# Attention phase: the weighted sums are turned and divided by VectorE in 32x32 blocks instead of by TensorE, and the packing jobs change places

## The chip, the cores and the metric

The kernel runs on one core of one Trainium2 chip. The metric is the device time of one execution in microseconds (us); three runs of the kernel before were timed, and one more was taken by the hardware profiler. The engines are TensorE (PE; its weight loads are PEld), VectorE (DVE), ScalarE (ACT), GpSimd (POOL) and SyncE (SP).

## The reference

32 sequences of 256 tokens with 128 features (8192 tokens) go through a half feed-forward block with 8 experts (two chosen per token, and a shared one), then attention with 16 heads of 8 features, then the same feed-forward block again. The change lies in the attention alone:

```
x = x + 0.5 * ffn(layernorm(x))
x = x + attn(layernorm(x))
x = x + 0.5 * ffn(layernorm(x))

attn(x): Q, K, V = x @ W_Q.T, x @ W_K.T, x @ W_V.T        # 16 heads of 8
         probs = softmax(causal(Q @ K.T / sqrt(8)))
         return (probs @ V, heads side by side) @ W_O.T
```

## The kernel before

The three phases run one after the other, each over 16 chunks of 512 tokens; x stays on the chip. A chunk of the attention phase (`attention_phase`) is two sequences b = 0, 1. A sequence is worked in four units j = 0 to 3. A unit (b, j) holds four heads, one in each of the four groups of 32 partitions that `q_pack` and `k_pack` have. So a chunk has eight units, written (0,0) to (0,3) and (1,0) to (1,3), and the loop body `turn` of each engine goes through them in that order. Nothing schedules at run time: the order on each engine is the order in which the code is written.

For each unit:

- `begin_scores` and `score_head` (L956, L966; three parts i = 0, 1, 2 in two PSUM banks) make the scores with queries on the partitions, and `maxima` (L1136) on VectorE takes their row maxima. This is done five units ahead (`unit_ahead`). Part i waits until the maxima of part i - 2 are taken, across units too.
- `head_t` (L998) makes the scores of the present unit with keys on the partitions, with the maxima already folded in; `exponents` (L1214) on ScalarE writes `probs`; `mask` (L1256) on GpSimd zeroes the upper triangle. In `both`, the L998 matmuls of the unit and the L966 matmuls of parts 0 and 1 of the unit ahead are issued side by side.
- `weigh` (L1038, sixteen matmuls) multiplies the masked `probs` of the unit before by `v_ones` (eight columns of V, one of ones, zeros up to 32) into `o_bank`: 32 rows for each group, of which nine carry data. `take_o` (L1220) on ScalarE copies the bank to `o_t` after each unit.

All else is jobs: each is some TensorE work into one of two PSUM banks, taken turn by turn, and then its taking by VectorE or ScalarE. A job waits until the one two before it in the list has been taken (`begin`, `job_at`). `PLACES` writes by hand in which unit, and at which of three places within it, each job stands; `SHIFT` says for which chunk. The jobs are x (turn of the normalised input, L882), q and k (projections, L870, taken by both engines at L1189 and L1098), Q and K with two digits (selection into the packs, L899; taken at L1103 by VectorE for Q00 and Q10, at L1193 for Q01 and Q11 and L1197 for all K by ScalarE), v (L870, L1200), m (the maxima turned, L937, and added to `q_pack`, L1108), o with two digits (the weighted sums turned, four 128x128 turns, L913; taken by a reciprocal L1113 and a product L1115 on VectorE), y (the quotients turned back, two turns, L922; split into a high and a low half at L1204 on ScalarE and L1121 on VectorE) and z (the output projection, L870, added to x at L1124).

Order on TensorE within a unit: `both`, jobs of place 0, `weigh` of the unit before, scores part 2 of the unit ahead, jobs of places 1 and 2. Order on VectorE: maxima 0 and 1, jobs of place 0, maxima 2, jobs of place 1, then in (1,1) the layer-norm statistics of a later chunk (`norm`, L76, L85) and in (1,2) its scaling (`scale`, L110), then jobs of place 2. ScalarE: exponents, jobs of place 0, `take_o`, jobs of places 1 and 2. GpSimd: the mask, and in (1,1) the root for the layer norm (L92, L94).

Unit ahead (0,0) needs Q01 and K01 taken, unit ahead (1,0) needs Q11 and K11 taken; these units are begun in `both` of (0,3) and of (1,3).

Of the kernel before, what the change touches and what calls it, by code (L numbers as in the profile page):

```python
# [12 lines left out]
P = 128  # L13
# [12 lines left out]
MAX_ROW = 3 * HEAD  # L26
SCALE = float(HEAD) ** -0.5
# [34 lines left out]
LN_STEPS = 2 * TILES  # L62

# [654 lines left out]
def select_heads(nc, consts, done):  # L718
# [35 lines left out]
SHIFT = {n: -2 if n == "x" else -1 if n in ("m00", "m01") or n[0] in "qkQKv" else 1 if n in ("o10", "o11", "y1", "z1")  # L754
         else 0 for n in JOBS}
# [22 lines left out]
def attention_phase(nc, x, consts, w, norms):  # L778

    with ExitStack() as ctx:  # L780
# [6 lines left out]
        def sem(name):  # L787
# [19 lines left out]
        o_t = [sb(f"o_t{s}", [P, UNITS, SEQ], F32) for s in range(2)]  # L807
        inv = sb("inv", [P, 2, UNITS, GROUPS], F32)
        y = sb("y", [P, 2, P], F32)
# [10 lines left out]
        xhi_done, qkhi_done, yhi_done, inv_done = (sem(n) for n in ("xhi_done", "qkhi_done", "yhi_done", "inv_done"))  # L820
        mask_begun = sem("mask_begun")
        scored, max_done = sem("scored"), sem("max_done")
        st_done, exp_done, masked, pv_done, o_done = (
            sem(n) for n in ("st_done", "exp_done", "masked", "pv_done", "o_done"))
# [20 lines left out]
        def packed(pack, name):  # L845

            b, half = int(name[1]), int(name[2])
            return pack[:, 2 * half:2 * half + 2, b * SEQ:(b + 1) * SEQ]

# [10 lines left out]
        def _(pe):  # L860
# [14 lines left out]
            def job(c, slot, name):  # L875
# [25 lines left out]
                elif kind == "v":  # L901
                    dst, done = begin(c, name)
                    for t in range(TILES):
                        tile = slice(t * P, (t + 1) * P)
                        last = product(dst[:, tile], ((xt_hi[:, tile], w_hi[:, 2, :]), (xt_hi[:, tile], w_lo[:, 2, :]),
                                                      (xt_lo[:, tile], w_hi[:, 2, :])))
                elif kind == "o":

                    b, t = int(name[1]), int(name[2])
                    pe.wait_ge(o_done, c * 2 * UNITS + (b + 1) * UNITS)  # L910
                    dst, done = begin(c, name)
                    for j in range(UNITS):
                        last = nc.tensor.transpose(dst[:, j * P:(j + 1) * P], o_t[b][:, j, t * P:(t + 1) * P],  # L913
                                                   ident[:, :])
                elif kind == "y":
                    b = int(name[1])

                    wait_taken(pe, c, f"o{b}0")
                    wait_taken(pe, c, f"o{b}1")
                    dst, done = begin(c, name)  # L920
                    for t in range(2):
                        last = nc.tensor.transpose(dst[:, t * P:(t + 1) * P], y[:, t, :], ident[:, :])  # L922
# [103 lines left out]
            def weigh(c, slot, b, j):  # L1026
# [6 lines left out]
                wait_count(pe, o_done, unit)  # L1033
                for t in range(2):
                    for g in range(GROUPS):
                        src = (probs[j % 2][:, g // 2, (g % 2) * SEQ:(g % 2 + 1) * SEQ] if t == 0
                               else probs[j % 2][:, 2, g * P:(g + 1) * P])
                        last = nc.tensor.matmul(o_bank[g * ROWS:(g + 1) * ROWS, t * P:SEQ],  # L1038
                                                v_ones[slot][:, 2 * b + t, GROUPS * g + j, :], src,
                                                start=(t == 0), stop=(t == 1), skip_group_check=True)  # L1040
# [23 lines left out]
            turn_jobs(job, -1, 1, JOBS[:-4])  # L1064
            for j in range(UNITS):
                scores(0, 0, 0, j)
            turn_jobs(job, -1, 1, JOBS[-4:])
# [6 lines left out]
        def _(dve):  # L1074
# [12 lines left out]
            def job(c, slot, name):  # L1087
# [21 lines left out]
                elif kind == "o":  # L1109

                    b, t = int(name[1]), int(name[2])
                    o = src[:, :].rearrange("p (j g r) -> p j g r", j=UNITS, r=ROWS)
                    nc.vector.reciprocal(inv[:, t, :, :], o[:, :, :, HEAD]).then_inc(inv_done, 1)  # L1113
                    dve.wait_ge(inv_done, c * 4 + 2 * b + t + 1)
                    last = nc.vector.tensor_tensor(y[:, t, :].rearrange("p (g j d) -> p j g d", j=UNITS, d=HEAD),  # L1115
                                                   o[:, :, :, 0:HEAD],
                                                   inv[:, t, :, :].unsqueeze(3).to_broadcast([P, UNITS, GROUPS, HEAD]),
                                                   ALU.mult)
                elif kind == "y":
                    dve.wait_ge(yhi_done, c * 2 + int(name[1]) + 1)  # L1120
                    last = nc.vector.tensor_tensor(yt_lo[:, :], src[:, 0:SEQ], yt_hi[:, :], ALU.subtract)  # L1121
# [4 lines left out]
                last.then_inc(done, 1)  # L1126

# [10 lines left out]
            def turn(c, slot):  # L1138
                for b in range(2):
                    for j in range(UNITS):  # L1140
# [4 lines left out]
                        turn_jobs(job, c, slot, places[0])  # L1145
                        if ahead:
                            maxima(ahead[0], *ahead[2:], parts=(2,))
                        turn_jobs(job, c, slot, places[1])
                        if b == 1 and j == 1:
                            norm(c + 2)  # L1150
                        if b == 1 and j == 2:
                            scale(c + 2)
                        turn_jobs(job, c, slot, places[2])


            for s in range(2):
                nc.vector.memset(neg_max[s][:, :, :, :, :].rearrange("p a b c d -> p (a b c d)"), 0.0)
                v = v_ones[s][:, :, :, :].rearrange("p t h r -> p (t h) r")
                nc.vector.memset(v[:, :, HEAD + 1:ROWS], 0.0)
                last = nc.vector.memset(v[:, :, HEAD:HEAD + 1], 1.0)  # L1160
            last.then_inc(buffers_set, 1)
            turn_jobs(job, -1, 1, JOBS[:-4])
# [3 lines left out]
            turn_jobs(job, -1, 1, JOBS[-4:])  # L1166
            maxima(0, 1, 0)
            run_chunks(turn)
            turn_jobs(job, CHUNKS, 0, JOBS)

        @block.scalar
        def _(act):
            def job(c, slot, name):
                kind = name[0]
                if kind in "moz" or (kind == "Q" and name[2] == "0"):
                    return
                if kind == "y":
                    b = int(name[1])
                    if b == 1:
                        wait_taken(act, c, "z0")  # L1180
                    elif not is_first(c):

                        wait_taken(act, c - 1, "z1")
# [15 lines left out]
                elif kind == "v":  # L1199
                    nc.scalar.activation(v_ones[slot][:, :, :, 0:HEAD],  # L1200
                                         src[:, :].rearrange("p (t h d) -> p t h d", t=TILES, d=HEAD),
                                         ACT.Copy).then_inc(done, 1)
                elif kind == "y":
                    nc.scalar.activation(yt_hi[:, :], src[:, 0:SEQ], ACT.Copy).then_inc(yhi_done, 1)  # L1204
# [36 lines left out]
            take_o(CHUNKS - 1, 1, UNITS - 1)  # L1241
# [3 lines left out]
        def _(pool):  # L1245
# [20 lines left out]
            run_chunks(turn)  # L1266

# [75 lines left out]
```

## Time and profile before

| | us |
|---|---|
| three runs | 1207.71, 1214.66, 1216.27; median 1214.66 |
| the profiled execution | 1208.36 |
| its span, first to last instruction | 1205.8 |
| attention phase, first to last of it, within the span | about 335 to 893 |
| one chunk of its steady part | 33.3 |

The profiled execution spends 2.6 us outside its span. Busy time over the whole span is PE 1106.7 (92%), DVE 1001.9 (83%), ACT 789.6 (65%) and POOL 562.8 (47%), but this mixes three phases. The middle phase is to be read by itself, chunk by chunk: it repeats with the same row times in every chunk. Times in a timeline are counted from the start of the span. A line number is that of the kernel before.

### The profile page before, as it was taken

The page shows a single profiled execution, that of the slowest core. Times are in us where ns is not written, and L with a number is a line of the kernel's source. Part 1 is how long each engine was busy: PE and PEld are TensorE (multiplying, and loading weights), DVE is VectorE, ACT ScalarE, POOL GpSimd, SP SyncE. Part 2 cuts the span into 40 slices and gives each one's busy share as a digit, 9 for nine tenths or more (in the row PEclk, how much of TensorE's full clock was granted, in tenths as well). Part 3 has the DMA queues.
Part 4 walks back from the last instruction along what each step waited for, and adds up shares of the span by engine and source line. Part 5 has one row for each costly group of instructions (what it writes and reads, how often), then busy time and mean ns, then how long its engine had stood idle before and what let it go on. Part 6 is the DMA issues. An engine that isn't in the chain of part 4 may idle for free. (4 is left out here: it accounts for less than half of the span.)

```text
span 1205.8 us, 31981 instructions
## 1 busy us (share of the span) xinstructions
PE 1106.7 (92%) x11588; PEld 683.5 (57%) x11588; DVE 1001.9 (83%) x2589; ACT 789.6 (65%) x1545; POOL 562.8 (47%) x722
## 2 busy tenths in 40 slices
PE   2899999999979989989999989989979999999998
PEld 1566666666525555555555555555545666666665
DVE  5889899898767888888888888888858898898985
ACT  4676767767526676676766766676646767666664
POOL 2566666666503233333333323333325666666655
PEclk9899999999968999999999999999988999999999
DMA  4442443432200000000000000000004434435333
GB/s 127 152 158 86 155 135 105 141 110 104 71 1 1 2 2 2 1 2 2 2 2 2 2 2 2 1 2 2 2 2 142 154 109 136 132 110 158 117 123 97
DMA packets 59865, 80.11 MB, mean 66 GB/s; under 512 B 5568, under 2 KB 26944, under 8 KB 59712
## 3 DMA queue, kind: packets, MB, share of 16 engines
q1 hardware_dynamic: 59712, 78.08, 20.5%
q8 instruction: 95, 1.56, 0.5%
q14 instruction: 58, 0.48, 0.1%
HBM read 73.34 MB, written 4.72 MB: 65 GB/s over the span
## 5 line engine op out<-in xcount | busy, mean ns | idle before, releaser
L696 POOL TENSOR_TENSOR h_lo<-h,h_hi 128x512 f16<-128x512 f32 x288 | 333.2, 1157 | 234.6 <-ACT h_hi L643 232.5
L1256 POOL TENSOR_SCALAR_AFFINE_SELECT probs_at<-probs_at 128x512 f32<-128x512 f32 x256 | 156.3, 634 | 343.9 <-ACT probs_at L1214 343.9
L1136 DVE TENSOR_REDUCE neg_max_at<-score_at 128x2 f16<-128x512 f32 (+1 forms) x384 | 253.9, 690 | 69.9 <-PE score_at L966 64.6
L1214 ACT ACTIVATE probs_at<-prob_at 128x512 f32<-128x512 f32 x384 | 201.7, 599 | 78.3 <-PE prob_at L998 76.4
L635 ACT ACTIVATE a<-a 128x512 f32<-128x512 f32 x256 | 149.0, 582 | 130.5 <-PE a L547 125.6
L435 DVE TENSOR_TENSOR prod<-a,gate_wide 128x512 f32<-128x512 f32 x256 | 175.9, 687 | 48.2 <-ACT a L635 46.6
L563 PE MATMUL y_b<-w_hi,h_hi 128*128 128x128 f16 x1152 | 208.2, 219 | 2.6 <-POOL h_lo L696 2.6
L563 PE MATMUL y_b<-w_lo,h_hi 128*128 128x128 f16 x1152 | 208.1, 219 | 0.0
L563 PE MATMUL y_b<-w_hi,h_lo 128*128 128x128 f16 x1152 | 208.0, 219 | 0.0
L643 ACT ACTIVATE h_hi<-h 128x512 f16<-128x512 f32 x288 | 179.5, 623 | 17.4 <-DVE h L445 16.7
L445 DVE TENSOR_TENSOR h<-prod,b 128x512 f32<-128x512 f32 x256 | 174.4, 681 | 5.3 <-issue 0.4
L956 PE MATMUL score_at<-causal,ident_b 128*128 128x256 bf16 (+1 forms) x384 | 109.2, 319 | 34.2 <-DVE neg_max_at L1136 16.2
L966 PE MATMUL score_at<-k_pack_at,q_pack_at 32*128 32x128 f16 (+1 forms) x1024 | 131.8, 248 | 0.0
L563 PEld LDWEIGHTS y_b<-w_hi,h_hi 128*128 128x128 f16 x1152 | 112.9, 98 | 29.7 <-issue 3.1
L563 PEld LDWEIGHTS y_b<-w_lo,h_hi 128*128 128x128 f16 x1152 | 112.9, 98 | 26.8
L563 PEld LDWEIGHTS y_b<-w_hi,h_lo 128*128 128x128 f16 x1152 | 112.8, 98 | 0.0
L1038 PE MATMUL o_at<-probs_at,v_ones_at 128*32 128x256 f32 (+1 forms) x2048 | 110.9, 334 | 1.7 <-POOL probs_at L1256 1.7
L547 PE MATMUL a<-xt_hi,w_hi 128*128 128x512 f16 x288 | 110.4, 383 | 0.4 <-DVE prod L435 0.4
L547 PE MATMUL a<-xt_hi,w_lo 128*128 128x512 f16 x288 | 110.4, 383 | 0.0
L547 PE MATMUL a<-xt_lo,w_hi 128*128 128x512 f16 x288 | 110.2, 383 | 0.0
L547 PE MATMUL b<-xt_hi,w_hi 128*128 128x512 f16 x288 | 109.9, 382 | 0.0
L547 PE MATMUL b<-xt_hi,w_lo 128*128 128x512 f16 x288 | 109.9, 382 | 0.0
(139 smaller groups left out, 1960.0 us busy)
## 6 DMA issues: line engine op xcount, KB each, us to landing
gate_wide<-gate_rows SPq DMA_DIRECT2D x256, 256.0 KB, 5.4
x<-in_L_attn_x_dram SPq DMA_DIRECT2D x16, 256.0 KB, 6.1
out_dram<-x SPq DMA_DIRECT2D x16, 256.0 KB, 6.9
raw_w<-in_L_ffn_w_dram SPq DMA_DIRECT2D x3, 512.0 KB, 4.9
gate_rows<-gate_rows SPq DMA_DIRECT2D x32, 16.0 KB, 1.4
raw_w<-in_L_ffn_sw_dram SPq DMA_DIRECT2D x3, 64.0 KB, 3.6
raw_attn<-in_L_attn_W_Q_dram SPq DMA_DIRECT2D x1, 64.0 KB, 4.7
raw_attn<-in_L_attn_W_K_dram SPq DMA_DIRECT2D x1, 64.0 KB, 3.5
```

What stands on the lines that cost most here:

```text
L435: nc.vector.tensor_tensor(prod[k][:, :], a_bank[k][:, :], gate_wide[c % 2][:, e - 1, :], ALU.mult).then_inc(prod_done, 1)
L445: nc.vector.tensor_tensor(h[e % 3][:, :], prod[k][:, :], b_bank[k][:, :], ALU.mult).then_inc(h_done, 1)
L547: last = nc.tensor.matmul(dst[k][:, :], ws[:, e, :], xs[s][:, :], start=(i == 0), stop=(i == 2))
L563: last = nc.tensor.matmul(y[:, tile], hs[k][:, tile], ws[:, e, :], start=(e == 0 and t == 0 and i == 0), stop=(e == STEPS - 1 and t == TIL ...
L635: nc.scalar.activation(dst[:, :], a_bank[k][:, :], ACT.Silu).then_inc(silu_done, 1)
L643: nc.scalar.activation(h_hi[k][:, :], h[k][:, :], ACT.Copy).then_inc(hhi_done, 1)
L696: nc.gpsimd.tensor_tensor(h_lo[k][:, :], h[k][:, :], h_hi[k][:, :], ALU.subtract).then_inc(hlo_done, 1)
L966: last = nc.tensor.matmul(view[:, h, :], q_pack[slot][rows, groups[h], q0:q0 + P], k_pack[slot][rows, groups[h], first:first + keys], star ...
L1038: last = nc.tensor.matmul(o_bank[g * ROWS:(g + 1) * ROWS, t * P:SEQ], v_ones[slot][:, 2 * b + t, GROUPS * g + j, :], src, start=(t == 0), ...
L1136: nc.vector.tensor_reduce(dst, src, AX.X, ALU.max, negate=True).then_inc(max_done, 1)
L1214: nc.scalar.activation(probs[j % 2][:, i, :], prob_bank[i][:, :], ACT.Exp, scale=SCALE).then_inc(exp_done, 1)
L1256: nc.gpsimd.affine_select(out=p, in_=p, compare_op=ALU.is_ge, fill=0.0, base=0, pattern=[[0, GROUPS], [1, P]], channel_multiplier=-1).then ...
```

## The change

`weigh` no longer writes each unit into the same half bank. `v_ones` now holds, for heads of even units, V and the one in the first 16 of 32 columns, and for heads of odd units in the last 16, with zeros elsewhere; units 0 and 1 add up in the left half of `o_bank`, units 2 and 3 in the right half. A whole sequence stays in the bank, and `take_o` and the jobs o and y are gone. In their place VectorE has four steps per sequence (`divide`): a turn of the whole bank in 32x32 blocks (128x512), a reciprocal (128x32), a product (128x256) and a turn back (128x256). The high half of y is then made on ScalarE (`split_y`, from SBUF) and the low half on GpSimd (`low_y`), each in the next unit. The steps stand in units (0,0) and (1,0). The order of the jobs changes with it: 18 in place of 24.

```
-PLACES = (((), ("q",), ("k",)), (("o10",), ("o11",), ("Q00",)), (("K00",), ("Q01",), ("K01",)),
-          (("m10", "m11"), ("y1",), ()),
-          (("z1",), ("Q10",), ("K10",)), (("o00",), ("o01",), ("Q11",)), (("K11",), ("y0",), ("v",)),
-          (("m00", "m01"), ("x",), ("z0",)))
+PLACES = (((), ("q",), ("k",)), (("Q00",), ("Q01",), ("K00",)), (("K01",), ("z1",), ()), (("m10", "m11"), ("v",), ()),
+          ((), ("Q10",), ("K10",)), (("Q11",), ("K11",), ()), (("z0",), (), ()), (("m00", "m01"), ("x",), ()))
...
+        def last_weighed(do, c, b, j):
+            if j == 0 and b == 1:
+                do(c, 0)
+            elif j == 0 and exists(c - 1):
+                do(c - 1, 1)
...
 # TensorE, z and weigh
-                    wait_taken(pe, c, "y" + name[1])
+                    pe.wait_ge(ylo_done, 2 * c + int(name[1]) + 1)
...
-                wait_count(pe, o_done, unit)
+                if j == 0:
+                    wait_count(pe, o_step, (2 * c + b - 1) * O_STEPS + 1)
...
+                        pair = slice(j // 2 * SEQ + t * P, (j // 2 + 1) * SEQ)
+                        last = nc.tensor.matmul(o_bank[g * ROWS:(g + 1) * ROWS, pair],
                                                 v_ones[slot][:, 2 * b + t, GROUPS * g + j, :], src,
+                                                start=(t == 0 and j % 2 == 0), stop=(t == 1 and j % 2 == 1),
...
 # VectorE
+            def divide(c, b, step):
+                n = 2 * c + b
+                if step > 0:
+                    dve.wait_ge(o_step, n * O_STEPS + step)
+                if step == 0:
+                    dve.wait_ge(pv_done, (n + 1) * UNITS)
+                    done = nc.vector.transpose(o_rows[:, :, :, :].rearrange("p n i r -> p (n i r)"), o_bank[:, :])
+                elif step == 1:
+                    done = nc.vector.reciprocal(inv[:, :, :], o_rows[:, :, :, HEAD])
+                elif step == 2:
+                    done = nc.vector.tensor_tensor(y[:, :, :, :].rearrange("p s n (i d) -> p (s n) i d", d=HEAD),
+                                                   o_rows[:, :, :, 0:HEAD],
+                                                   inv[:, :, :].unsqueeze(3).to_broadcast(
+                                                       [P, 2 * SEQ // ROWS, 2, HEAD]), ALU.mult)
+                else:
+                    wait_count(dve, ylo_done, n)
+                    done = nc.vector.transpose(yt[:, :], y[:, :, :, :].rearrange("p s n r -> p n s r"))
+                done.then_inc(o_step, 1)
...
                             maxima(ahead[0], *ahead[2:], parts=(0, 1))
                         turn_jobs(job, c, slot, places[0])
+                        last_weighed(lambda *seq: divide(*seq, 0), c, b, j)
                         if ahead:
                             maxima(ahead[0], *ahead[2:], parts=(2,))
+                        last_weighed(lambda *seq: divide(*seq, 1), c, b, j)
                         turn_jobs(job, c, slot, places[1])
+                        last_weighed(lambda *seq: divide(*seq, 2), c, b, j)
...
                         turn_jobs(job, c, slot, places[2])
+                        last_weighed(lambda *seq: divide(*seq, 3), c, b, j)
...
 # ScalarE, after the jobs of place 0, and GpSimd, after the mask
+            def split_y(c, b):
+                act.wait_ge(o_step, (2 * c + b + 1) * O_STEPS)
...
+                nc.scalar.activation(yt_hi[:, :], yt[:, :], ACT.Copy).then_inc(yhi_done, 1)
...
+                        last_weighed(split_y, c, b, j - 1)
...
+            def low_y(c, b):
+                pool.wait_ge(yhi_done, 2 * c + b + 1)
+                nc.gpsimd.tensor_tensor(yt_lo[:, :], yt[:, :], yt_hi[:, :], ALU.subtract).then_inc(ylo_done, 1)
...
+                        last_weighed(low_y, c, b, j - 1)
```

## Rows read from the trace of the kernel before

**Rows 1.** Windows, the eight units of one chunk: length; each engine busy (count); clock; DMA.
```profile
595.62:599.58 3.96, 3.88 (x42) 1.96 (x42) 3.10 (x6) 2.69 (x6) 1.22 (x2) 1.00 0.00 0
599.58:604.90 5.32, 4.14 (x46) 2.40 (x46) 5.16 (x11) 3.37 (x7) 1.22 (x2) 1.00 0.01 3
604.90:609.43 4.53, 3.52 (x42) 1.74 (x42) 2.71 (x5) 3.59 (x7) 1.22 (x2) 1.00 0.00 0
609.43:613.26 3.83, 3.51 (x47) 2.07 (x47) 3.26 (x6) 2.34 (x5) 1.22 (x2) 1.00 0.02 4
613.26:616.86 3.60, 3.57 (x47) 2.09 (x47) 2.84 (x6) 2.39 (x5) 1.22 (x2) 1.00 0.00 0
616.86:620.66 3.80, 3.80 (x47) 2.45 (x47) 3.05 (x8) 2.44 (x6) 1.22 (x2) 1.00 0.01 2
620.66:624.55 3.89, 3.84 (x53) 2.40 (x53) 3.53 (x15) 3.40 (x8) 2.37 (x4) 1.00 0.02 4
624.55:628.95 4.40, 4.06 (x56) 2.63 (x55) 4.09 (x10) 2.93 (x6) 1.24 (x3) 1.00 0.01 2
```

**Rows 2.** Waits, 400 to 900 us: total, times, longest.
```profile
PEld score_at L956 <- ACT q_pack_at L1193: 17.7, 14, 1.3
```

**Rows 3.** Timeline, unit (1,0): start, length, engine, instruction, idle before.
```profile
613.26 0.28 PE L998 MATMUL prob_at<-q_pack_at,k_pack_at 32*128 32x256 f16 x1
...
613.73 1.29 DVE L1136 TENSOR_REDUCE neg_max_at<-score_at 128x4 f16<-128x512 f32 x2 [0.21 <-PE score_at L966]
614.02 0.23 PE L870 MATMUL job_at<-attn_hi,yt_hi_at 128*128 128x128 f16 x1
...
614.46 0.86 PE L1038 MATMUL o_at<-probs_at,v_ones_at 128*32 128x256 f32 x16
...
615.25 0.28 PE L956 MATMUL score_at<-causal,ident_b 128*128 128x256 bf16 x1
...
615.47 0.39 PE L966 MATMUL score_at<-k_pack_at,q_pack_at 32*128 32x256 f16 x2
...
615.89 0.70 DVE L1136 TENSOR_REDUCE neg_max_at<-score_at 128x2 f16<-128x512 f32 x1 [0.55 <-PE score_at L966]
...
616.86 0.28 PE L998 MATMUL prob_at<-q_pack_at,k_pack_at 32*128 32x256 f16 x1
```

**Rows 4.** Groups by line and form, whole span, VectorE: count; busy, mean ns; idle.
```profile
L1103 DVE CAST q_pack_at<-job_at 128x512 f16<-128x512 f32 x32 | 21.8, 680 | 2.2 <-PE job_at L899 2.1
...
L1115 DVE TENSOR_TENSOR y_at<-job_at,inv_at 128x128 f32<-128x128 f32 x64 | 18.6, 291 | 2.2
...
L1113 DVE RECIPROCAL inv_at<-job_at 128x16 f32<-128x16 f32 x64 | 15.8, 247 | 4.7 <-PE job_at L913 4.7
L1121 DVE TENSOR_TENSOR yt_lo_at<-job_at,yt_hi_at 128x256 f16<-128x256 f32 x32 | 13.6, 424 | 7.7 <-ACT yt_hi_at L1204 6.3
...
L372 DVE RECIPROCAL below<-below 128x32 f32<-128x32 f32 x32 | 11.3, 353 | 1.1
```

**Rows 5.** The same view, GpSimd.
```profile
L696 POOL TENSOR_TENSOR h_lo<-h,h_hi 128x512 f16<-128x512 f32 x288 | 333.2, 1157 | 234.6 <-ACT h_hi L643 232.5 <-PE y_b L563 0.9
```

**Rows 6.** Timeline, VectorE alone, 595 to 634 us.
```profile
596.57 2.09 DVE L1136 TENSOR_REDUCE neg_max_at<-score_at 128x4 f16<-128x512 f32 x3
599.40 1.39 DVE L1098 TENSOR_TENSOR q_stack_at<-job_at,q_stack_at 64x512 f16<-64x512 f32 x2 [0.75 <-ACT q_stack_at L1189]
...
621.93 2.06 DVE L1136 TENSOR_REDUCE neg_max_at<-score_at 128x4 f16<-128x512 f32 x3
...
624.54 1.11 DVE L110 TENSOR_SCALAR xn<-x,moments,rstd 128x128 f32<-128x128 f32 x4
```

**Rows 7.** Timeline, all engines: the wait for packs; the last chunk's scaling beside masks.
```profile
609.01 0.48 PE L956 MATMUL score_at<-causal,ident_b 128*128 128x512 bf16 x2 [1.01 <-ACT q_pack_at L1193]
...
882.90 2.39 POOL L1256 TENSOR_SCALAR_AFFINE_SELECT probs_at<-probs_at 128x512 f32<-128x512 f32 x4
883.05 2.33 DVE L110 TENSOR_SCALAR xn<-x,moments,rstd 128x128 f32<-128x128 f32 x4 [0.28 <-POOL rstd L94]
```

More of the change, by code:

```diff
@@ L26 @@
 MAX_ROW = 3 * HEAD
+OUT_ROWS = ROWS // 2
 SCALE = float(HEAD) ** -0.5
@@ L62 @@
 LN_STEPS = 2 * TILES
+O_STEPS = 4
 def chunk_rows(x, c):
@@ L738, in select_heads @@
                             ALU.add).then_inc(done, 1)
-PLACES = (((), ("q",), ("k",)), (("o10",), ("o11",), ("Q00",)), (("K00",), ("Q01",), ("K01",)),
-          (("m10", "m11"), ("y1",), ()),
-          (("z1",), ("Q10",), ("K10",)), (("o00",), ("o01",), ("Q11",)), (("K11",), ("y0",), ("v",)),
-          (("m00", "m01"), ("x",), ("z0",)))
+PLACES = (((), ("q",), ("k",)), (("Q00",), ("Q01",), ("K00",)), (("K01",), ("z1",), ()), (("m10", "m11"), ("v",), ()),
+          ((), ("Q10",), ("K10",)), (("Q11",), ("K11",), ()), (("z0",), (), ()), (("m00", "m01"), ("x",), ()))
 JOBS = [name for unit in PLACES for place in unit for name in place]
-SHIFT = {n: -2 if n == "x" else -1 if n in ("m00", "m01") or n[0] in "qkQKv" else 1 if n in ("o10", "o11", "y1", "z1")
-         else 0 for n in JOBS}
+SHIFT = {n: -2 if n == "x" else -1 if n in ("m00", "m01") or n[0] in "qkQKv" else 1 if n == "z1" else 0 for n in JOBS}
+FIRST_SCORES = JOBS.index("m00")
 def has_job(name, c):
@@ L806, in attention_phase @@
         probs = [sb(f"probs{s}", [P, 3, CHUNK], F32) for s in range(2)]
-        o_t = [sb(f"o_t{s}", [P, UNITS, SEQ], F32) for s in range(2)]
-        inv = sb("inv", [P, 2, UNITS, GROUPS], F32)
-        y = sb("y", [P, 2, P], F32)
+        o_rows = sb("o_rows", [P, 2 * SEQ // ROWS, 2, OUT_ROWS], F32)
+        inv = sb("inv", [P, 2 * SEQ // ROWS, 2], F32)
+        y = sb("y", [P, 2, SEQ // ROWS, OUT_ROWS], F32)
+        yt = sb("yt", [P, SEQ], F32)
         yt_hi, yt_lo = sb("yt_hi", [P, SEQ], F16), sb("yt_lo", [P, SEQ], F16)
@@ L819, in attention_phase @@
         buffers_set = sem("buffers_set")
-        xhi_done, qkhi_done, yhi_done, inv_done = (sem(n) for n in ("xhi_done", "qkhi_done", "yhi_done", "inv_done"))
+        xhi_done, qkhi_done, yhi_done, ylo_done = (sem(n) for n in ("xhi_done", "qkhi_done", "yhi_done", "ylo_done"))
         mask_begun = sem("mask_begun")
         scored, max_done = sem("scored"), sem("max_done")
-        st_done, exp_done, masked, pv_done, o_done = (
-            sem(n) for n in ("st_done", "exp_done", "masked", "pv_done", "o_done"))
+        st_done, exp_done, masked, pv_done, o_step = (
+            sem(n) for n in ("st_done", "exp_done", "masked", "pv_done", "o_step"))
         block = ctx.enter_context(nc.Block())
@@ L906, in job @@
                                                       (xt_lo[:, tile], w_hi[:, 2, :])))
[L907 to L922, printed above, removed]
                 elif kind == "z":
-                    wait_taken(pe, c, "y" + name[1])
+                    pe.wait_ge(ylo_done, 2 * c + int(name[1]) + 1)
                     dst, done = begin(c, name)
@@ L1037, in weigh @@
                                else probs[j % 2][:, 2, g * P:(g + 1) * P])
-                        last = nc.tensor.matmul(o_bank[g * ROWS:(g + 1) * ROWS, t * P:SEQ],
+                        pair = slice(j // 2 * SEQ + t * P, (j // 2 + 1) * SEQ)
+                        last = nc.tensor.matmul(o_bank[g * ROWS:(g + 1) * ROWS, pair],
                                                 v_ones[slot][:, 2 * b + t, GROUPS * g + j, :], src,
-                                                start=(t == 0), stop=(t == 1), skip_group_check=True)
+                                                start=(t == 0 and j % 2 == 0), stop=(t == 1 and j % 2 == 1),
+                                                skip_group_check=True)
                 last.then_inc(pv_done, 1)
@@ L1062, in turn @@
                         turn_jobs(job, c, slot, places[2])
-            turn_jobs(job, -1, 1, JOBS[:-4])
+            turn_jobs(job, -1, 1, JOBS[:FIRST_SCORES])
             for j in range(UNITS):
                 scores(0, 0, 0, j)
-            turn_jobs(job, -1, 1, JOBS[-4:])
+            turn_jobs(job, -1, 1, JOBS[FIRST_SCORES:])
             scores(0, 0, 1, 0)
@@ L1108, in job @@
                     last = nc.vector.tensor_tensor(q, src[:, :].rearrange("p (g q) -> p g q", q=P), q, ALU.add)
[L1109 to L1121, printed above, removed]
                 elif kind == "z":
@@ L1153, in turn @@
                         turn_jobs(job, c, slot, places[2])
+                        last_weighed(lambda *seq: divide(*seq, 3), c, b, j)
             for s in range(2):
                 nc.vector.memset(neg_max[s][:, :, :, :, :].rearrange("p a b c d -> p (a b c d)"), 0.0)
-                v = v_ones[s][:, :, :, :].rearrange("p t h r -> p (t h) r")
-                nc.vector.memset(v[:, :, HEAD + 1:ROWS], 0.0)
-                last = nc.vector.memset(v[:, :, HEAD:HEAD + 1], 1.0)
+                v = v_places(s)
+                nc.vector.memset(v[:, :, 1:3, :].rearrange("p n i r -> p n (i r)"), 0.0)
+                nc.vector.memset(v[:, :, 0:4:3, HEAD + 1:OUT_ROWS], 0.0)
+                last = nc.vector.memset(v[:, :, 0:4:3, HEAD:HEAD + 1], 1.0)
             last.then_inc(buffers_set, 1)
-            turn_jobs(job, -1, 1, JOBS[:-4])
+            turn_jobs(job, -1, 1, JOBS[:FIRST_SCORES])
             dve.wait_ge(buffers_set, 1)
@@ L1165, in _ @@
                 maxima(0, 0, j)
-            turn_jobs(job, -1, 1, JOBS[-4:])
+            turn_jobs(job, -1, 1, JOBS[FIRST_SCORES:])
             maxima(0, 1, 0)
             run_chunks(turn)
+            for step in range(O_STEPS):
+                divide(CHUNKS - 1, 1, step)
             turn_jobs(job, CHUNKS, 0, JOBS)
@@ L1174, in job @@
                 kind = name[0]
-                if kind in "moz" or (kind == "Q" and name[2] == "0"):
+                if kind in "mz" or (kind == "Q" and name[2] == "0"):
                     return
[L1177 to L1183, printed above, removed]
                 src, done = take(act, c, name)
@@ L1199, in job @@
                 elif kind == "v":
-                    nc.scalar.activation(v_ones[slot][:, :, :, 0:HEAD],
-                                         src[:, :].rearrange("p (t h d) -> p t h d", t=TILES, d=HEAD),
+                    wait_count(act, pv_done, (c - 1) * 2 * UNITS)
+                    nc.scalar.activation(v_places(slot)[:, :, 0:4:3, 0:HEAD],
+                                         src[:, :].rearrange("p (n i d) -> p n i d", i=2, d=HEAD),
                                          ACT.Copy).then_inc(done, 1)
-                elif kind == "y":
-                    nc.scalar.activation(yt_hi[:, :], src[:, 0:SEQ], ACT.Copy).then_inc(yhi_done, 1)
+            def split_y(c, b):
+                act.wait_ge(o_step, (2 * c + b + 1) * O_STEPS)
+                if b == 1:
+                    wait_taken(act, c, "z0")
+                elif not is_first(c):
+                    wait_taken(act, c - 1, "z1")
+                nc.scalar.activation(yt_hi[:, :], yt[:, :], ACT.Copy).then_inc(yhi_done, 1)
             def exponents(c, b, j):
@@ L1240, in _ @@
             run_chunks(turn)
-            take_o(CHUNKS - 1, 1, UNITS - 1)
+            split_y(CHUNKS - 1, 1)
             turn_jobs(job, CHUNKS, 0, JOBS)
@@ L1266, in _ @@
             run_chunks(turn)
+            low_y(CHUNKS - 1, 1)
 def macaron_kernel(nc, L0_attn_x, L0_attn_W_Q, L0_attn_W_K, L0_attn_W_V, L0_attn_W_O, L0_ffn_router_w,
```

12 lines of the change are left out of this document (2 added, 10 removed).

## The prediction

> **What bounds the kernel now.** The page comes first: TensorE is busy for 92% of the span and VectorE for 83%, but over three phases. The change lies in the middle one, so I cut one steady chunk into its eight units, from the first L998 matmul of a unit to that of the next [rows 1]. The lengths are 3.96, 5.32, 4.53, 3.83, 3.60, 3.80, 3.89, 4.40: 33.33 us. Look at the two busy columns beside each length. (0,1) has VectorE at 5.16 of 5.32 us and TensorE at 4.14: VectorE sets it. (0,2) has neither above 3.6 of 4.53 us: it waits. The table of waits names for what, ScalarE's writing of the packs, 14 times 1.3 us at most [rows 2], and the timeline shows TensorE standing for 1.01 us at 609.01 [rows 7]. (1,1) has TensorE at all of it.
>
> Next the timeline of a unit without a stall, (1,0) [rows 3], gives the chain inside a unit. From L998 to the first job 0.76 us; the job (z) 0.44; `weigh` 0.79 to L956; 0.22 to L966; 0.42 until the last maximum starts; it takes 0.70; 0.27 later the next unit's L998 starts. Sum 3.60, of which 3.16 belongs to every unit and 0.44 is the job at place 0. Jobs at places 1 and 2 lie on TensorE under the last maximum. The first two maxima start 0.47 after L998 and take 1.29 together, so a VectorE operation of 512 columns holds the next one back by 0.60. A second condition on every unit: VectorE must have the first maximum done before L956 of part 2 may start, and must get through all that stands in its queue. So I walk each unit with both chains. TensorE's clock is granted in full in all eight units (1.00, the 2.4 GHz level) [rows 1].
>
> **What the change costs and frees.** Of each chunk go 16 turns of o and 4 of y from TensorE, 8 copies (and the read of the y bank, which becomes one of SBUF) from ScalarE, and from VectorE four pairs of reciprocal (247 ns) and product (291 ns) and two subtractions (424 ns) [rows 4]: 3.0 us. VectorE gets twice four steps.
> - Turn of 128x512 out of PSUM. No row turns blocks. Nearest: the cast of 128x512 out of PSUM, 680 ns [rows 4], holding the next by 0.60; I take 0.68. Lower bound: the three maxima and casts show no less than 0.60 for 512 columns, so 0.60. Upper bound, by the slowest per element here: reciprocals of 16 and 32 columns, 247 and 353 ns, are 6.6 ns per column, so 3.4 us.
> - Reciprocal of 128x32: 353 ns [rows 4], hold 0.38.
> - Product 128x256 and turn back 128x256: nearest 424 ns for 128x256 [rows 4]; 0.42 each. They depend on each other, so no overlap inside the pair; the last holds the next by 0.34. Bounds: 0.29 (the 128x128 row) and, for the turn, 256 times 6.6 ns, 1.7.
> Sum 0.68 + 0.35 + 0.42 + 0.42 = 1.87, twice 3.7 us: 0.7 more than before. VectorE is not relieved; what counts is where it falls. `low_y` on GpSimd: 512 columns take 1157 ns [rows 5], so 0.58 to 1.16 for 256, I take 0.67.
>
> The Trainium skill (Vector Engine (DVE) Microarchitecture Reference, 3.8) says that the 32x32 turn is pipelined to one element per cycle per lane. Its VectorE: DVE Perf Modes (The three transpose paths) gives 311 ns for a 128x128 bf16 turn by VectorE. An estimate from that page, with 384 more columns at the 1.04 ns that it counts per element, is 0.71 us for the large turn; the sum would stay within 1 us of mine. No row here shows it.
>
> Now the walk, in time since each unit's L998.
>
> (1,0), before 3.60. No job at place 0: 3.16. Maxima until 1.76; the large turn waits for `weigh`, issued at 0.76 and 0.86 long [rows 3], done at 1.62: hidden. The turn holds the last maximum to 2.30 where its scores are there at 2.19: length 3.27. Behind it on VectorE: reciprocal (from 2.90), Q10 (0.60), product, turn back; VectorE is free at 4.67, that is 1.40 into (1,1).
>
> (1,1), before 3.80. The first maximum ends at 2.09, TensorE is at L956 at 0.76 + 0.32 (Q11) + 0.79 = 1.87, so it waits for 2.14; then 0.22, 0.42, 0.70, 0.27: 3.74. Here the turn back is late for 0.2 us. The statistics follow: they and an o pair (0.49) put the first maximum of (1,2) at 1.27 before [rows 6]; without the pair, 0.83.
>
> (1,2), before 3.89: 3.16 + z0 0.44 = 3.60. z0 needs `low_y`: turn back done at 1.45 of (1,1), ScalarE after exponents and Q11 at 2.98, GpSimd done at 3.7; z0 is at 4.5. Slack 0.8, and 0.3 at `low_y`'s upper bound.
>
> (1,3), before 4.40. Four scalings, 1.11 us [rows 6], begin after the last maximum of (1,2). In the last chunk the same four took 2.33 beside masks on GpSimd [rows 7]. The mask of (1,2) stands behind the root and ends 3.47 into (1,2), the scaling could start at 3.23: I add 0.2. Maxima from 0.96 to 2.25, two mask additions and the last maximum at 0.60 each: last maximum ends at 4.03; 4.30.
>
> The Trainium skill (SBUF — State Buffer, Who interferes with whom) says that VectorE in a two-port mode, or with two SBUF inputs, and GpSimd lock each other out for a whole instruction. Rows 7 agree (2.33 against 1.11). By it the product, now with two SBUF inputs, could be held by a mask; in this walk it falls at 3.9 in (1,0) and 5.1 from (0,0), where no mask runs, and it is priced at nothing.
>
> (0,0), before 3.96. It was 0.14 long because z0 and the low half of x held up the first maximum to 0.95 [rows 6]; z0's addition is gone from there: 3.82, TensorE's q and k being the bound. VectorE: maxima, large turn, last maximum to 3.2, reciprocal to 3.5, all inside the time in which it stood for q anyway (0.75 us at 599.40 [rows 6]). Then q halves 3.64 to 5.03 (1.39 [rows 6]), product to 5.45, k halves to 6.85, turn back to 7.25. Before, k ended at 6.60. So 0.6 us late.
>
> (0,1), before 5.32. First maximum at 7.20 from (0,0), its end 7.90, L956 7.94, scores at 8.58; meanwhile maximum 1 (7.80) and Q00 (8.40); last maximum 9.0 to 9.7; next unit at 9.97. So 9.97 - 3.82 = 6.15. VectorE sets this unit wholly.
>
> (0,2), before 4.53. K01 at place 0, 0.32: 3.48. Q00 is free at 9.1, K00 follows on TensorE, ScalarE has it done at 10.3, then exponents, then K01 at 2.65 into (0,2); the packs are wanted after z1, at 2.85. So the wait of 1.01 us goes, with 0.2 us of slack. z1 needs `low_y` at 4.8 of (0,1): ample.
>
> (0,3), before 3.83: maxima, two additions, last maximum on VectorE as before; v (0.67) lies under the last maximum. 3.83.
>
> Sum: 3.82 + 6.15 + 3.48 + 3.83 + 3.27 + 3.74 + 3.60 + 4.30 = 32.19 against 33.33: 1.14 us less, 16 times 18 us. The end of the phase (before: copy, turns, reciprocals, products, turns, halves, z; after: the four steps, halves, z) I hold equal within 1 us. The profiled execution took 1208.4, 2.6 of it outside the span: it comes to 1190. It lay 6 us under the median of three, 1214.66, on which scale it is 1196. I predict 1193.
>
> **Rivals.**
> - The wait for packs only moves (13%). K01 has 0.2 us of slack, and ScalarE needs exponents in front of it. If K01 or the bank chain Q00, K00 is late, (0,2) keeps its 1.01 us: 16 x 1.05 = 17 us back, 1210. For: ScalarE is 3.59 of 4.53 us busy there [rows 1]. Against: two of its three pack jobs now lie a unit earlier and the o copy is gone.
> - The turns cost two ns per element in place of one (11%): 768 columns twice a chunk, 1.5 us more, less 0.24 of VectorE's standing before q: 21 us, 1214. No change.
> - VectorE becomes slower than before through the turns (11%), the case on the other side. Each further ns per element is 1.54 us a chunk, in (0,0)/(0,1) and (1,0)/(1,1). The gain of 1.14 and the slack of 0.24 are gone at 0.9 ns more, 1.95 ns per element. At 3 ns the chunk is 1.14 + 0.24 - 3.0 = 1.6 us longer: 1193 + 45 = 1238. For: f32 blocks, never timed here. Against: every streaming row of VectorE here costs about one ns per element (424 to 680 ns for 256 more).
> - It gains more (10%): the turn near its lower bound, product and turn back at 0.3, late links in (1,1) and (0,1) shorter: 0.6 us a chunk more, 1183.
>
> **How the numbers follow.** My forecast has 55%. A measurement tells about 1% from no change, 12 us. Faster by more: most of the forecast's 55 (its own range 1183 to 1203) and the last rival's 10, 61 in all. Slower by more: the third rival and part of the second, 14. Within: 25. The range: below, the larger gain and half as much again, 1176; above, it takes in the moved wait and the turns at two ns, 1217; the 3.4 us bound is left out.
>
> **What would show it.** The large turn at 0.6 to 0.75 us and the turn back near 0.42; in a steady chunk (0,1) near 6.2 with VectorE filled, (0,2) near 3.5 with no wait for packs, (1,0) near 3.3, the chunk at 32.2. Wrong: turns over 1.3 us; TensorE standing for K01 or Q01 in (0,2); a granted clock under 1.00, since TensorE now stands some 1.7 us in (0,1); a mask or scaling lengthened beside product or turn back.

## The result and the profile after

The changed kernel takes 1226.12 us (median of 4 runs, 1224.05 to 1227.06) against 1215.47: a ratio of 1.010, 95% interval 1.0058 to 1.0143. 1193 was forecast, with 1217 as the upper end. The kernel is 1.0% slower: a small loss, but its interval lies wholly above 1. The profiled execution took 1226.33 us, that of the kernel before 1208.36. Where the executions of one kernel spread widely, the text below gives their range beside the median.

The page's first line and its row of TensorE's granted clock, in tenths of full speed over 40 slices, and the same row of the kernel before:

```profile
span 1224.6 us, 31036 instructions
...
PEclk9899999999958788899978888898888999999999
...
PEclk9899999999968999999999999999988999999999
```

The digits 7 and 8 in the middle third are new. The same view by unit, for one chunk, (0,0) to (1,3) [answers to rows 1]; the third number from the end is the granted clock:

```profile
502.19:506.00 3.81, 3.81 (x42) 1.96 (x42) 3.51 (x7) 2.42 (x5) 1.22 (x2) 1.00 0.00 0
506.00:512.79 6.79, 4.29 (x42) 1.91 (x42) 5.94 (x10) 4.64 (x9) 1.89 (x3) 0.86 0.01 4
512.79:518.10 5.31, 5.31 (x44) 2.78 (x45) 2.22 (x4) 2.30 (x5) 1.23 (x2) 0.54 0.00 0
518.10:521.93 3.83, 3.83 (x57) 2.53 (x57) 3.28 (x6) 1.89 (x4) 1.22 (x2) 1.00 0.02 4
521.93:525.18 3.25, 3.12 (x40) 1.75 (x40) 2.79 (x6) 2.38 (x5) 1.22 (x2) 1.00 0.00 0
525.18:528.77 3.59, 3.31 (x41) 1.68 (x41) 3.46 (x8) 3.18 (x7) 1.86 (x3) 1.00 0.00 0
528.77:532.37 3.60, 3.13 (x44) 1.78 (x43) 3.34 (x14) 1.61 (x4) 2.40 (x4) 1.00 0.02 5
532.37:536.38 4.01, 3.74 (x49) 2.28 (x49) 3.73 (x8) 2.17 (x4) 1.22 (x2) 1.00 0.00 0
```

The chunk takes 34.19 us, 0.86 more than before. (Its units are timed from L994, which was L998.) Six units are at or under their forecast: 3.81, 3.83, 3.25, 3.59, 3.60, 4.01 against 3.82, 3.83, 3.27, 3.74, 3.60, 4.30. The two that are over, (0,1) with 6.79 for 6.15 and (0,2) with 5.31 for 3.48, are the two whose clock isn't 1.00. (0,2) shows TensorE busy for all of its 5.31 us; [rows 1] had 3.52 of 4.53.

The new instructions, by line and form [answers to rows 4 and 5]:

```profile
L1121 DVE STREAM_TRANSPOSE o_rows_at<-o_at 128x512 f32<-128x512 f32 x32 | 22.8, 711 | 4.6 <-PE o_at L1036 4.6
L1131 DVE STREAM_TRANSPOSE yt_at<-y_at 128x256 f32<-128x256 f32 x32 | 14.3, 445 | 1.1
...
L1125 DVE TENSOR_TENSOR y_at<-o_rows_at,inv_at 128x256 f32<-128x256 f32 x32 | 13.3, 417 | 0.5
L1123 DVE RECIPROCAL inv_at<-o_rows_at 128x32 f32<-128x32 f32 x32 | 10.6, 332 | 0.1
```

So the turns are not what is slow: 711 and 445 ns. Now TensorE's timeline into (0,1), alone; in brackets how long it stood and for whom:

```profile
507.37 0.38 PE L911 MATMUL job_at<-q_stack_at,sel_q 128*128 128x256 f16 x2 [0.53 <-DVE q_stack_at L1097]
507.67 0.86 PE L1036 MATMUL o_at<-probs_at,v_ones_at 128*32 128x256 f32 x16
...
510.36 0.28 PE L952 MATMUL score_at<-causal,ident_b 128*128 128x256 bf16 x1 [1.82 <-DVE neg_max_at L1142]
```

VectorE's queue in the same stretch:

```profile
507.25 0.42 DVE L1125 TENSOR_TENSOR y_at<-o_rows_at,inv_at 128x256 f32<-128x256 f32 x1
507.70 1.39 DVE L1097 TENSOR_TENSOR k_stack_at<-job_at,k_stack_at 64x512 f16<-64x512 f32 x2
509.13 0.45 DVE L1131 STREAM_TRANSPOSE yt_at<-y_at 128x256 f32<-128x256 f32 x1
509.60 1.30 DVE L1142 TENSOR_REDUCE neg_max_at<-score_at 128x4 f16<-128x512 f32 x2
```

And windows of one microsecond after it:

```profile
510.00:511.00 1.00, 0.64 (x4) 0.32 (x5) 1.00 (x3) 0.02 (x1) 0.73 (x2) 0.95 0.00 0
511.00:512.00 1.00, 0.86 (x4) 0.31 (x4) 1.00 (x2) 0.46 (x1) 0.00 (x0) 0.50 0.00 0
516.00:517.00 1.00, 1.00 (x9) 0.23 (x3) 0.00 (x0) 0.00 (x0) 0.00 (x0) 0.50 0.00 0
517.00:518.00 1.00, 1.00 (x9) 0.76 (x8) 0.82 (x2) 0.00 (x0) 0.00 (x0) 0.64 0.00 0
518.00:519.00 1.00, 1.00 (x19) 0.77 (x18) 0.73 (x2) 0.47 (x1) 0.00 (x0) 1.00 0.00 0
```

TensorE stands 0.53, then 1.82 us, and the clock goes from 2.4 to 1.2 GHz just behind it, at about 510.9, and back at about 517.7. Before, it stood 0.53 and 0.65 us at the same two points:

```profile
600.94 0.63 PE L913 MATMUL job_at<-ident,o_t_at 128*128 128x128 f32 x4 [0.53 <-DVE q_stack_at L1098]
603.01 0.28 PE L956 MATMUL score_at<-causal,ident_b 128*128 128x256 bf16 x1 [0.65 <-DVE neg_max_at L1136]
```

The fall comes in each of the fourteen steady chunks. In eleven it lasts about 7 us, as here; in three it goes on through (0,3), and the chunk takes 37.0 us. (0,2) and (0,3) of one of these:

```profile
615.34:620.96 5.62, 5.62 (x45) 2.79 (x45) 2.41 (x4) 2.30 (x5) 1.23 (x2) 0.50 0.01 3
620.96:627.33 6.37, 6.37 (x56) 4.06 (x57) 3.28 (x5) 1.80 (x4) 1.22 (x2) 0.53 0.00 0
```

The Trainium skill (TensorE: Matmul & The Clock Gate, Part 1: The HAM clock gate) says that the engine's activity decides between these two levels; these rows agree. Whether it is the standing that does it, and what it costs, is for the experiments.

### The profile page after: what moved, and what is told of

It is laid out like the page before. It is cut to its first block and busy times, and to the rows that moved or that the text cites. A ratio compares the mean times of both kernels' runs of the same rounds, so it can differ in the third digit from the quotient of the medians.

```text
span 1224.6 us, 31036 instructions
## 1 busy us (share of the span) xinstructions
PE 1116.7 (91%) x11268; PEld 669.8 (55%) x11268; DVE 1010.2 (82%) x2559; ACT 748.3 (61%) x1417; POOL 584.0 (48%) x754
## 5 line engine op out<-in xcount | busy, mean ns | idle before, releaser
L952 PE MATMUL score_at<-causal,ident_b 128*128 128x256 bf16 (+1 forms) x384 | 124.0, 347 | 45.3 <-DVE neg_max_at L1142 42.7
L962 PE MATMUL score_at<-k_pack_at,q_pack_at 32*128 32x128 f16 (+1 forms) x1024 | 143.9, 264 | 0.0
L1036 PE MATMUL o_at<-probs_at,v_ones_at 128*32 128x256 f32 (+1 forms) x2048 | 122.8, 362 | 1.1 <-POOL probs_at L1260 1.1
L994 PE MATMUL prob_at<-q_pack_at,k_pack_at 32*128 32x256 f16 (+1 forms) x1024 | 118.1, 259 | 0.4 <-issue 0.4
```

The source lines that it names most:

```text
L952: nc.tensor.matmul(view[:, :, keys - P:keys], consts["ident_b"][:, :], consts["causal"][:, :].unsqueeze(1).to_broadcast([P, len(groups), P ...
L962: last = nc.tensor.matmul(view[:, h, :], q_pack[slot][rows, groups[h], q0:q0 + P], k_pack[slot][rows, groups[h], first:first + keys], star ...
```

## The experiments

Theory A: TensorE's standing in (0,1), which VectorE's longer queue makes, brings the clock to half. B: the new waits themselves cost it. C: the chunk holds less TensorE work, so the clock falls wherever the work stands.

**fill14.** Extra matmuls where TensorE stands:

```
+            def fill(n):
+                for _ in range(n):
+                    nc.tensor.matmul(o_bank[:, SEQ:2 * SEQ], ident16[:, :],
+                                     w_hi[:, 0:2, :].rearrange("p i n -> p (i n)"),
+                                     start=False, stop=True, skip_group_check=True)
...
+                        if b == 0 and j == 1:
+                            fill(14)
                         if ahead:
                             scores(*ahead, parts=(2,))
```

> The changed kernel, with 14 more TensorE matmuls (128x256, f16, constant operands) issued in unit (0,1) right behind the weighing, where TensorE stands for 1.82 us in each chunk. They write into the half of the bank of weighted sums that the next weighing overwrites. Theory A (TensorE's standing there is what brings the clock down to its half level for about 7 us of each chunk, and only (0,1) and (0,2) pay): granted clock 1.00 in the whole attention phase, the chunk falls from 34.2 to about 31.8 us, 1186 to 1192 us in all, 2 to 2.5% under the kernel before. Rival B (the loss comes from what the packs and divisions wait for, the clock being a side effect): the chunk stays at 34.2 or grows by the matmuls' 1.5 us where they don't fit, 1226 to 1240. Rival C (the clock falls because the whole chunk holds less TensorE work, wherever it stands): 1.5 us of work in 34 leaves the clock at about 0.90, 1222 or more.

1187.15 us (1186.28 to 1188.27), ratio 0.9747, interval 0.9713 to 0.9782. Its units (0,0) to (0,2), same view:

```profile
524.45:528.26 3.81, 3.81 (x43) 1.95 (x43) 3.52 (x7) 2.42 (x5) 1.22 (x2) 1.00 0.00 0
528.26:534.62 6.36, 5.28 (x56) 3.10 (x55) 5.94 (x10) 4.42 (x9) 1.89 (x3) 1.00 0.00 0
534.62:538.11 3.49, 3.35 (x45) 1.86 (x45) 2.27 (x4) 2.52 (x5) 1.23 (x2) 1.00 0.03 7
```

Nothing but matmuls without use was added, and 39 us went. The clock is 1.00 in every steady chunk, (0,2) takes 3.49 us and the chunk 31.94. VectorE's order and its 5.94 busy us in (0,1) are untouched, so B is out.

**late.** The product and the turn back of the second sequence move from (0,0) to (0,1), with z1 and v to later places:

```
-          ... (("K01",), ("z1",), ()), (("m10", "m11"), ("v",), ()), ... (("z0",), (), ()) ...
+          ... (("K01",), (), ()), (("m10", "m11"), ("z1",), ()), ... (("z0",), ("v",), ()) ...
...
+                        if b == 1:
+                            last_weighed(lambda *seq: divide(*seq, 2), c, b, j)
+                        elif j == 1 and exists(c - 1):
+                            divide(c - 1, 1, 2)
```

(step 3 likewise, `split_y` and `low_y` one unit later)

> The changed kernel, with the product and the turn back of a chunk's second sequence moved on VectorE from between and behind the k and q halves of (0,0) to behind the last maximum of (0,1), with the halves of y one unit later, z1 in (0,3) and v in (1,2). VectorE's queue ahead of the first maximum of (0,1) is 0.87 us shorter, so TensorE stands 0.95 us in place of 1.82. Theory A: clock 1.00, (0,1) near 5.3 us, chunk about 31, 1175 to 1183 us. Rival B (waits of packs and divisions): only the 0.87 us are won, 16 times, 1212. Rival C (less TensorE work per chunk brings the clock down): clock stays near 0.90, 1210 to 1215.

A miss: four executions from 1217.49 to 1255.28 us (median 1247.31), with a mean granted clock of 0.92 in the shortest, which is the traced one, and 0.89 in the longest. Even the shortest is far over the 1183. The part on VectorE came as forecast, the part on the clock didn't. The two units (0,1) and (0,2) of a chunk with the full clock, and what TensorE stood in them:

```profile
503.55:508.98 5.43, 3.65 (x43) 1.81 (x43) 5.31 (x9) 4.00 (x8) 1.22 (x2) 1.00 0.01 2
508.98:512.46 3.48, 3.06 (x38) 1.55 (x38) 2.50 (x5) 2.82 (x6) 1.74 (x3) 1.00 0.00 0
```

```profile
504.91 0.38 PE L911 MATMUL job_at<-q_stack_at,sel_q 128*128 128x256 f16 x2 [0.53 <-DVE q_stack_at L1097]
506.97 0.28 PE L952 MATMUL score_at<-causal,ident_b 128*128 128x256 bf16 x1 [0.89 <-DVE neg_max_at L1142]
508.25 0.38 PE L911 MATMUL job_at<-k_stack_at,sel_k 128*128 128x256 f16 x2 [0.35 <-DVE q_pack_at L1102]
```

Chunks like this one take 31.0 us; they are five of the fourteen steady ones. Two chunks on, the same three pieces stand there, and the windows of one microsecond give 0.64 at 570 and 0.50 from 571 on; the third row shows the first matmuls that are longer for it (0.59 for 0.38):

```profile
566.94 0.38 PE L911 MATMUL job_at<-q_stack_at,sel_q 128*128 128x256 f16 x2 [0.53 <-DVE q_stack_at L1097]
569.00 0.28 PE L952 MATMUL score_at<-causal,ident_b 128*128 128x256 bf16 x1 [0.90 <-DVE neg_max_at L1142]
570.28 0.59 PE L911 MATMUL job_at<-k_stack_at,sel_k 128*128 128x256 f16 x2 [0.35 <-DVE q_pack_at L1102]
```

So the longest piece halved (1.82 to 0.89) is not enough. My reading from here on is that A must speak of all standing close together. It is a reading only: these two chunks stand alike, and one lost its clock.

**hole_before.** The kernel before with a spare write on VectorE ahead of the first maximum of (0,1):

```
+                        if b == 0 and j == 1:
+                            nc.vector.memset(scratch[:, 0:1344], 0.0)
```

> The kernel before, with one VectorE write of a spare tile (128x1344, about 1.17 us) ahead of the first maximum of (0,1), so that TensorE stands about 1.8 us there in place of 0.65. Nothing else of the change is in it. Theory A: the clock falls to its half level in each chunk as in the changed kernel, the chunk grows by 1.2 for the write and about 2.4 for the half clock, 33.3 to 36.9, 1215 + 57 = 1272 us. Rivals B and C (the fall needs the new order, or the smaller TensorE work of the change): clock 1.00, only the write is paid, 1215 + 19 = 1234 us.

1388.75 us (1385.95 to 1410.35), ratio 1.140 (1.134 to 1.146), clock 0.828. TensorE stands 2.04 us where 1.8 was expected:

```profile
550.56 0.39 PE L957 MATMUL score_at<-causal,ident_b 128*128 128x256 bf16 x1 [2.04 <-DVE neg_max_at L1137]
```

The fall comes with the standing alone, without anything of the change: with A, against B and C. Its size is far over the 1272, since the half level doesn't end in (0,2). (0,1) to (1,0) of one chunk:

```profile
545.75:553.53 7.78, 5.21 (x46) 2.99 (x45) 7.06 (x13) 3.37 (x7) 1.23 (x2) 0.75 0.01 3
553.53:560.41 6.88, 6.00 (x43) 2.59 (x43) 2.22 (x4) 3.71 (x7) 1.23 (x2) 0.50 0.00 0
560.41:566.32 5.91, 5.91 (x46) 3.18 (x46) 3.28 (x5) 2.34 (x5) 1.23 (x2) 0.50 0.00 0
566.32:572.37 6.05, 6.05 (x47) 3.15 (x47) 3.43 (x6) 2.50 (x5) 1.23 (x2) 0.50 0.01 3
```

Each of the last three costs some 2.3 us more at half speed (6.88, 5.91, 6.05 against 4.53, 3.83, 3.60 in [rows 1]). Why the level comes back after 7 us in most chunks of the changed kernel and later here isn't settled.

**hole_small**, with 672 in place of 1344:

> hole_before with half the write (128x672, about 0.6 us), so that TensorE stands about 1.2 us behind the weighing of (0,1) beside its 0.53 ahead of o10. Theory A: as in fill6, falls in part of the chunks: more than the 10 us that the writes cost, 1235 to 1300 us. If only standing over some length near 1.8 us counted: 1226 us at an undisturbed clock.

1291.03 us beside 1214.05, one run each, clock 0.905: 77 us for writes of 10. TensorE stands 1.33 us there, and five of fourteen steady chunks keep the full clock and take 34.0 to 34.3 us; the others take 37.8 to 46.0.

**old_places.** The changed kernel with its jobs in the old units:

```
+PLACES = (((), ("q",), ("k",)), ((), (), ("Q00",)), (("K00",), ("Q01",), ("K01",)), (("m10", "m11"), (), ()),
+          (("z1",), ("Q10",), ("K10",)), ((), (), ("Q11",)), (("K11",), (), ("v",)), (("m00", "m01"), ("x",), ("z0",)))
```

> The changed kernel, with the jobs that are left in the units in which the kernel before had them (Q00 at the end of (0,1), K00, Q01, K01 in (0,2), z1 in (1,0), K11 and v in (1,2), z0 in (1,3)). Theory A: TensorE has even less to do in the stretch in which it stands, the clock falls too (0.90 or lower), and (0,2) gets its 1 us wait for packs back: 1240 us or more. Rival (the new places of the packs are what costs, turning and dividing on VectorE gains): below 1215 us with the clock at 1.00.

1337.35 us (1309.4 to 1350.23), clock 0.858 in the shortest, the traced one; TensorE stands 2.74 us in one piece there. The expected 1240 or more is exceeded by any of them. So the time says nothing about the places until the clock is held:

**old_fill**: old_places, with `fill(4)` ahead of the weighing in (0,1) and `fill(20)` behind it.

> The kernel of run old_places (turning and dividing on VectorE, jobs in their old places) with 4 extra matmuls ahead of the weighing of (0,1) and 20 behind it, where TensorE stood 2.74 us. Theory A: clock 1.00; the chunk is that of fill14 (31.8) plus the 1.0 us wait for packs in (0,2), near 32.8, so 1203 us; the difference to fill14 is what the packs' new places give, some 16 us, and the difference to before what the turning on VectorE gives, some 12 us. Rival (the places give most, the turning nothing): 1215 or more at a clock of 1.00.

1213.69 us, ratio 0.9973 (0.9954 to 0.9991), where 1203 was expected. Four of the fourteen steady chunks still lose the clock in (0,3), behind the 1.01 us for which TensorE waits for the packs at the end of (0,2). So this time is above what the kernel would take at the full clock. In a chunk at 1.00, (0,1) and (0,2):

```profile
771.66:777.62 5.96, 5.71 (x62) 3.73 (x61) 5.71 (x10) 3.51 (x7) 1.89 (x3) 1.00 0.00 0
777.62:782.15 4.53, 3.51 (x42) 1.74 (x42) 2.31 (x4) 3.32 (x6) 1.23 (x2) 1.00 0.01 4
```

Its eight units add up to 33.18 us, against 33.33 before and 31.94 in fill14. Taken in this order, the turning on VectorE gives 0.15 us a chunk and the jobs' new places 1.24: nearly all, as that run's rival had it. (The new places without the turning were not run.) (0,2) falls by 1.04 (4.53 to 3.49), (0,1) grows by 0.40 (5.96 to 6.36), and the other six give 0.60 together.

**fill6**: fill14 with 6.

> fill14 with 6 extra matmuls instead of 14: TensorE then stands about 1.2 us behind the weighing of (0,1), beside 0.53 ahead of Q00. Theory A: between the two, falls in some chunks and not in others, 1190 to 1220 us. If one piece over some length were all that counted, the 1.2 us left would leave either all chunks full (1187) or all half (1226).

1205.09 us, one run. TensorE stands 0.53, 1.07 and 0.35 us there. (0,1) and (0,2) of two chunks: in both (0,1) is the same to the hundredth and at full clock; behind the second the clock is 0.63 on average and (0,2) takes 4.64. Seven of the fourteen steady chunks are like the first.

```profile
502.07:508.43 6.36, 4.41 (x48) 2.32 (x48) 5.93 (x10) 4.42 (x9) 1.89 (x3) 1.00 0.00 1
508.43:511.92 3.49, 3.35 (x45) 1.86 (x45) 2.27 (x4) 2.52 (x5) 1.23 (x2) 1.00 0.00 0
534.01:540.37 6.36, 4.41 (x48) 2.32 (x49) 5.93 (x10) 4.42 (x9) 1.89 (x3) 1.00 0.00 0
540.37:545.01 4.64, 4.64 (x44) 2.33 (x45) 2.28 (x4) 2.52 (x5) 1.23 (x2) 0.63 0.01 2
```

**fill_far**: 7 matmuls behind the scores in (1,1) and 7 in (1,2).

> The changed kernel with 14 extra matmuls as in fill14, but 7 behind the scores of (1,1) and 7 behind those of (1,2), far from the standing of (0,1). Theory A: the fall in (0,1)/(0,2) stays, clock about 0.90 in the attention phase and 1226 to 1232 us. Rival C (the chunk's total TensorE work decides): the clock is 1.00 as in fill14 and the time near 1190.

1242.82 us, clock 0.919, one run. The same 14 matmuls that gave 39 us in (0,1) give nothing elsewhere: C is out. It is slower than the 1232 of A. In the trace, the half level goes on into (0,3) in eight of the fourteen steady chunks (37.2 to 37.4 us each), against three in the changed kernel; the other chunks are 0.34 longer than its 34.18, from the matmuls in (1,1) and (1,2). Why it lasts longer more often is open.

**late_fill** and **late_fill7**: late with `fill(4)` ahead of Q00, `fill(7)` behind the weighing of (0,1), `fill(4)` in (0,2); and with the 7 alone.

> The kernel of run late with extra TensorE matmuls (128x256, f16, into the half of the bank that is overwritten) where its trace shows TensorE standing: 4 ahead of Q00 in (0,1) (stands 0.53 us), 7 behind the weighing of (0,1) (0.89) and 4 behind the scores of (0,2). Theory A, as the runs have changed it (what brings the clock down is how much TensorE stands within some microseconds of (0,0) to (0,2), in one piece or several): clock 1.00 throughout, every chunk at the 31.0 us that late's undisturbed chunks took, 33.3 - 31.0 = 2.3 us times 16 = 37 under the kernel before, 1178 us. Rival (late's loss has another cause than standing): clock falls again, 1215 or more.

> late_fill with only its middle 7 matmuls, behind the weighing of (0,1). What is left standing is 0.53 us ahead of Q00 and 0.35 us ahead of K00, about what the kernel before has. Theory A: clock 1.00, 1173 us. If the smaller pieces count as much as the larger one, the clock falls in some chunks, 1180 to 1200 us.

1173.16 us (1172.33 to 1174.60), ratio 0.9639 (0.9614 to 0.9665), and 1174.12 in one run. Both have the chunk of 31.0 us that late had when undisturbed, in every steady chunk. This beats both kernels: 3.6% under the one before. With the 7 alone, 0.54 us ahead of Q00 and 0.35 ahead of K00 are left standing, and the clock holds.

**before_fill2**, the control: `fill(5)` ahead of the weighing of (0,1) in the kernel before.

> A control: the kernel before, with 5 extra matmuls (128x256, f16) ahead of the weighing of (0,1), behind which its TensorE stands 0.65 us; they write into the half of the bank that this kernel doesn't use. Its clock is granted in full already. Theory A (extra matmuls help by the clock alone): no gain, within 0.5% of the kernel before, clock as before. Rival (they help in another way, such as by keeping other engines apart): 1.5% or more faster, as in fill14 against the changed kernel.

1213.22 against 1213.30, ratio 0.9998 (0.9972 to 1.0024). In its trace the 0.65 us of standing are gone and (0,1) takes 5.33 us, as before: extra matmuls that don't change the clock give nothing.

The clock of the kernel before is not always full, though. Three of the fourteen steady chunks in this trace lose it in (0,3), behind the 1.01 us wait for packs in (0,2):

```profile
638.92:643.45 4.53, 3.52 (x42) 1.74 (x41) 2.71 (x5) 3.59 (x7) 1.23 (x2) 1.00 0.00 0
643.45:648.43 4.98, 4.97 (x46) 2.62 (x45) 3.19 (x5) 2.30 (x5) 1.23 (x2) 0.66 0.01 3
```

The unchanged kernel's twelve executions beside it run from 1208.13 us at a mean clock of 0.977 to 1218.15 at 0.966. So the trace in which [rows 1] stand, 1208.36 us with all steady chunks at 1.00, was among its shortest.

## Why the prediction was wrong

- The cost of the new VectorE steps was right: 711, 332, 417, 445 ns for 0.68, 0.35, 0.42, 0.42 us, and `low_y` 667 ns for 0.67. From the turn back (256 columns) to the large turn (512) it is 266 ns more, 1.04 ns per column, though one reads SBUF and the other PSUM. The Trainium skill (Vector Engine (DVE) Microarchitecture Reference, 3.8) says one element per cycle and lane for the turn; the two rows agree, at the rate of about one ns per column that VectorE's other rows had. The rivals on the turns' rate fell. The product took 407 to 426 ns each time, so no mask held it, and pricing that at nothing was right.
- The walk was nearly right where the clock was full. With it held (fill14), the chunk is 31.94 us for 32.19 and the kernel takes 1187.15 for 1193. Part of that closeness is luck, as errors of both signs cancel: (0,1) is 6.36 for 6.15, since the first maximum starts at 7.41 us from (0,0) and not at 7.20; (1,1) and (1,3) are 0.15 and 0.29 shorter than I had them.
- The wait for packs went, as said: 3.49 in (0,2). The rival in which it only moves fell.
- The step that failed is in (0,1), "VectorE sets this unit wholly", priced at 9.97 - 3.82 = 6.15, and with it (0,2) at 3.48: both take TensorE's full clock for granted behind the longer standing, and the cost of the half level is in the sum at nothing. I had seen that TensorE would stand there for some 1.7 us (1.82 measured) and set it beside what would prove me wrong, but as a case of its own it got no price and no chance. It was the term that decided. In the chunk shown the clock cost 0.43 us in (0,1) (6.79 for 6.36) and 1.82 in (0,2) (5.31 for 3.49), 2.25 in all (34.19 for 31.94); in the three chunks of 37.0 us it cost 5.1. Over the fourteen steady chunks that is about 40 us, and fill14 and the changed kernel differ by 39.
- The rows held a hint that I used only to say that the clock was full: before, (0,1) had TensorE busy for 4.14 of 5.32 us, the lowest share of the eight but for (0,2) behind it. The change put more on VectorE just there: 5.94 us busy for 5.16.
- I also gave the turning on VectorE a share in the gain. By old_fill it has 0.15 of 1.39 us a chunk.
- What stays open is the exact condition for the fall: which sum or spacing of pieces brings it, and how long it then lasts. Pieces of 1.8 to 2.7 us brought it in every steady chunk of four runs (the changed kernel, hole_before, old_places, fill_far); with the longest piece at 0.9 to 1.3 us it came in some chunks only.

## What to carry to other kernels

When a change lengthens the queue of one engine, work out how long TensorE stands for it and what it stood nearby already; if that grows, price the units behind it at the half clock too. If the work can't be moved, a few matmuls without use in the hole can pay: 14 took 39 us off the changed kernel, and 5 in the kernel before, whose clock was nearly full already, changed nothing. Do not read an experiment's time as the worth of its edit before the granted clock by unit is the same on both sides.

## What the runs showed of the hardware

The same standing doesn't always have the same effect: in fill6, late and hole_small (longest pieces 1.07, 0.89 and 1.33 us), chunks with equal rows in (0,1) kept the clock or lost it. And an added 0.6 us of VectorE's time in each chunk (hole_small) cost 77 us in all, more than I had expected. The unchanged kernel's mean clock varies too, from 0.966 to 0.977; in the trace of its control the loss stands behind the 1.01 us wait for packs.
